# Head variances from one more product of the query Gram matrix, the masked kv written straight out of PSUM, and two waits for GpSimd

### Which function is being tuned?

```python
qkv = xn @ Wqkv.T + bqkv              # xn: layer norm of x; 32 heads of 8 features
a = einsum('bthd,bshd->bhts', q, k)   # no softmax: ctx = q (k^T v)
ctx = einsum('bhts,bshd->bthd', a, v)
mean = ctx.mean(over tokens and the 8 features of a head)
var = ((ctx - mean) ** 2).mean(over the same)
attn = ((ctx - mean) * rsqrt(var + eps) * gn_w + gn_b) @ out_w.T + out_b
# second branch: token mixing, 9 paths of 64 hidden features, one path chosen per token
h = einsum('bsd,pdm->bspm', xmix, W1) + b1
paths = einsum('bspm,pmd->bspd', h, W2) + b2
out = x + attn + layernorm(xn + paths[argmax(tanh(xmix @ Wo1 + bo1) @ Wo2 + bo2)]) * gamma + beta
```

### Which lines change?

The products G Wq^T and G Wv^T were made together in four calls of 512 columns, and the query part was then multiplied by Wq again (four calls of 129 columns) to give Wq G Wq^T by head block. Now G Wv^T is made alone (`gram_values`), and Wq G (`query_grams`) in calls of 256 columns, with the query bias as a 257th column. kv^T times that gives a 128x257 product for each chunk (`maps`), whose last column is the bias part of the means. VectorE multiplies it elementwise by the map kv^T Wq and sums each row, for the variances, and sums the map times the token sums, for the means. `means` and `quadratic_form` fall away. The map is made after `hidden_split(5)` instead of after `hidden_split(8)`.

VectorE now adds the mean parts to kv inside its PSUM bank and masks each chunk out of the bank into SBUF on its own. The scores and the output row also stay in PSUM. Low part 0 on GpSimd waits for `path_biases`, low part 5 for `outw_scaled`. ScalarE makes high parts 3 and 4 before `choices(1)`. `attention_low(1)` moves behind `row_added(3)`. Some PSUM banks of `ffn` and `attention` are exchanged. The diff is cut: declarations of tiles and semaphores are left out, and the form of `choose`.

```diff
         bank = [ctx.enter_context(nc.psum_tensor(f"ps_bank{i}", [P, 512], F32)) for i in range(8)]
         ps_t = [bank[0], bank[1]]
-        ps_ffn = [bank[p % 2] for p in range(PAIRS)]
+        ps_ffn = [bank[i] for i in (6, 0, 6, 0)]
         ps_ffn_end = bank[4]
         ps_gram = bank[2]
         ps_turned = bank[4]
         ps_row = bank[2]
-        ps_gram_qv = [bank[4], bank[2]]
+        ps_gram_v = bank[4]
+        ps_query = bank[2]
         ps_kv = bank[3]
-        ps_query = bank[4]
-        ps_quad = bank[2]
-        ps_small = bank[3]
-        ps_attn = [bank[i] for i in (6, 5, 6, 5)]
-        ps_attn_end = bank[0]
+        ps_square = [bank[2], bank[3]]
+        ps_small = bank[3][:, GT - 4 * DC:GT]
+        ps_attn = [bank[i] for i in (1, 5, 1, 5)]
+        ps_attn_end = bank[6]
         ps_chain = bank[4]
         ps_value = bank[7]
         ps_mask = bank[7]
...
             w2_low(1)
             w2_low(2)
             w2_low(3)
+            pool.wait_ge(path_bias_ready, 1)
             hidden_low(0)
             hidden_low(1)
             hidden_low(2)
             hidden_low(3)
             hidden_low(4)
             head_pow()
+            pool.wait_ge(scaled_ready, 1)
             hidden_low(5)
             hidden_low(6)
...
                 act.wait_ge(spread_done, 1)
                 nc.scalar.activation(sum_rows[:, :], ps_chain[:, 0:D], ACT.Copy).then_inc(sum_rows_ready, 1)
 
-            def copy_queries_values():
-
-                for m in range(DC):
-                    act.wait_ge(gram_qv_done, m + 1)
-                    nc.scalar.activation(gram_qv[:, m, :, 0:P],
-                                         ps_gram_qv[m][:, :].rearrange("p (a n) -> p a n", n=P),
-                                         ACT.Copy).then_inc(gram_qv_ready, 1)
-
-            def query_products():
+            def copy_values():
+
+                act.wait_ge(gram_v_done, 1)
+                nc.scalar.activation(gram_v[:, :, :, 0:P], ps_gram_v[:, :].rearrange("p (c m n) -> p c m n", c=DC, n=P),
+                                     ACT.Copy).then_inc(gram_v_ready, 1)
+
+            def copy_queries():
 
                 act.wait_ge(query_done, 1)
-                nc.scalar.activation(query_gram[:, :, :],
-                                     ps_query[:, 0:DC * (P + 1)].rearrange("p (c n) -> p c n", n=P + 1),
-                                     ACT.Copy).then_inc(query_ready, 1)
+                nc.scalar.activation(query_gram[:, :, 0:D], halves(ps_query), ACT.Copy).then_inc(query_ready, 1)
 
             def gram_lower():
                 act.wait_ge(gram_turned, 1)
...
 
             def residual_kept_tile(p, t):
 
-                act.wait_ge(x_row_ready, p + 1)
+                act.wait_ge(x_row_ready, PAIRS)
                 if t == 0:
                     act.wait_ge(out_ready, p - 1)
                 elif p == PAIRS - 1:
...
             bias(1)
             bias(2)
             bias(3)
-            copy_queries_values()
+            copy_values()
+            copy_queries()
             hidden_high(0)
             attention_high(1)
-            query_products()
             bias(4)
             hidden_high(1)
             router(1)
+            turned_map()
             hidden_high(2)
             bias(5)
             bias(6)
-            choices(1)
             hidden_high(3)
             hidden_high(4)
+            choices(1)
             bias(7)
             bias(8)
             tokens_kept(0)
             hidden_high(7)
             tokens_kept(1)
             hidden_high(8)
-            turned_map()
             hidden_high(9)
             residual_kept(0)
             output_matrix()
...
                 for c in range(DC):
-                    nc.vector.tensor_copy(gram_qv[:, c, :, P], ps_gram[:, D + (P + 1) * c:D + (P + 1) * c + 1]
-                                          .to_broadcast([P, 2 * DC]))
+                    nc.vector.tensor_copy(gram_v[:, c, :, P], ps_gram[:, D + (P + 1) * c:D + (P + 1) * c + 1]
+                                          .to_broadcast([P, DC]))
 
...
-                    last = nc.vector.scalar_tensor_tensor(kv_full[:, c, :], mean_value[:, chunk(c)], key_sum[:, c:c + 1],
-                                                          ps_kv[:, (P + 1) * c:(P + 1) * c + P], ALU.mult, ALU.add)
+                    block = ps_kv[:, (P + 1) * c:(P + 1) * c + P]
+                    after["kv", c] = done(nc.vector.scalar_tensor_tensor(block, mean_value[:, chunk(c)],
+                                                                         key_sum[:, c:c + 1], block, ALU.mult, ALU.add))
+                for c in range(DC):
+                    block = ps_kv[:, (P + 1) * c:(P + 1) * c + P]
+                    dve.wait_ge(dve_done, after["kv", c])
+                    nc.vector.tensor_tensor(kv[:, c, :], block, head_mask, ALU.mult).then_inc(kv_ready, 1)
+
+            def feature_means():
+
+                dve.wait_ge(mapT_ready, 1)
+                for c in range(DC):
+                    last = nc.vector.scalar_tensor_tensor(mean_terms[:, c, :], ps_chain[:, D * c:D * (c + 1)], 1.0 / S,
+                                                          sum_rows[:, :], ALU.mult, ALU.mult,
+                                                          accum_out=mean_part[:, c:c + 1])
                 link(last)
-                nc.vector.tensor_tensor(kv[:, :, :], kv_full[:, :, :],
-                                        head_mask.rearrange("p (o n) -> p o n", o=1).to_broadcast([P, DC, P]),
-                                        ALU.mult).then_inc(kv_ready, 1)
-
-            def query_columns():
-
-                dve.wait_ge(query_ready, 1)
-                nc.vector.tensor_copy(q_cols[:, :, 1], bq_col)
-                nc.vector.scalar_tensor_tensor(q_cols[:, :, 0], query_gram[:, :, P], 1.0 / S, bq_col, ALU.mult,
-                                               ALU.add).then_inc(q_cols_ready, 1)
-
-            def feature_means():
-                dve.wait_ge(means_done, 1)
-                nc.vector.tensor_copy(ctx_cols[:, :, :], ps_small[:, DC:3 * DC].rearrange("p (c n) -> p c n", n=2))\
-                    .then_inc(means_ready, 1)
+                for c in range(DC):
+                    last = nc.vector.tensor_scalar(ctx_mean[:, c:c + 1], ps_square[c][:, D:D + 1],
+                                                   mean_part[:, c:c + 1], None, ALU.add)
+                last.then_inc(means_ready, 1)
+                for c in range(DC):
+                    nc.vector.tensor_copy(ctx_bias[:, c:c + 1], ps_square[c][:, D:D + 1])
 
             def quadratic():
 
-                dve.wait_ge(quad_done, 1)
-                for c in range(DC):
-                    last = nc.vector.scalar_tensor_tensor(quad[:, c, :], ps_quad[:, chunk(c)], 1.0,
-                                                          kv[:, c, :], ALU.mult, ALU.mult,
-                                                          accum_out=square_sum[:, c:c + 1])
-                after["quad"] = done(last)
+                dve.wait_ge(mapT_ready, 1)
+                for c in range(DC):
+                    last = nc.vector.scalar_tensor_tensor(quad[:, c, :], ps_square[c][:, 0:D], 1.0 / S, mapT[:, c, :],
+                                                          ALU.mult, ALU.mult, accum_out=square_sum[:, c:c + 1])
+                last.then_inc(quad_ready, 1)
 
             def deviations():
 
                 dve.wait_ge(avg_done, 1)
-                nc.vector.tensor_copy(head_avg[:, :], ps_small[:, 3 * DC:4 * DC])
-                link(nc.vector.tensor_tensor(dev[:, :], ctx_mean, ps_small[:, 3 * DC:4 * DC], ALU.subtract))
-                after["dev"] = done(nc.vector.tensor_tensor(dev[:, :], dev[:, :], dev[:, :], ALU.mult))
+                nc.vector.tensor_tensor(head_dev[:, :], ctx_bias[:, :], ps_small[:, 2 * DC:3 * DC], ALU.subtract)
+                after["dev"] = done(nc.vector.tensor_tensor(dev[:, :], ctx_mean[:, :], ps_small[:, 2 * DC:3 * DC], ALU.subtract))
 
             def feature_spread():
-                dve.wait_ge(dve_done, max(after["dev"], after["quad"]))
-                nc.vector.scalar_tensor_tensor(second[:, :], square_sum[:, :], 1.0 / S, dev[:, :], ALU.mult,
-                                               ALU.add).then_inc(second_ready, 1)
+                dve.wait_ge(dve_done, after["dev"])
+                dve.wait_ge(quad_ready, 1)
+                dve.nop(nofuse=True)
+                for c in range(DC):
+                    last = nc.vector.tensor_scalar(second[:, c:c + 1], dev[:, c:c + 1], dev[:, c:c + 1],
+                                                   square_sum[:, c:c + 1], ALU.mult, ALU.add)
+                last.then_inc(second_ready, 1)
 
             def head_variance():
                 dve.wait_ge(var_done, 1)
-                nc.vector.tensor_scalar(head_var[:, :], ps_small[:, 4 * DC:5 * DC], EPS, None, ALU.add)\
```

(142 more changed lines are left out.)

### Where does the old version spend its time?

One profiled execution on the slowest core, in us unless ns is written; L12 is line 12 of the kernel. 1 busy time (PEld: TensorE's weight loads), 2 busy tenths in 40 slices (PEclk: granted clock), 3 DMA queues, 4 the chain that ended last, 5 costly groups with the idle time before them and its releaser, 6 DMA issues.

```text
span 66.5 us, 1154 instructions; the slowest of 8 cores (65.5 to 66.5 us)
## 1 busy us (share of the span) xinstructions
PE 61.7 (93%) x377; PEld 51.2 (77%) x377; DVE 51.0 (77%) x153; ACT 37.9 (57%) x69; POOL 26.6 (40%) x33
## 2 busy tenths in 40 slices
PE   2999898899999999999999999999999999999920
PEld 1333496889889884489889788799989999999910
DVE  3537398899999976992775999598997899397850
ACT  0440359998947799697896098899439044102000
POOL 3104747750000009607087029739949820040300
PEclk9999999999999999999999999999999999999999
DMA  0898199988993000000000000000000005400224
GB/s 0 133 285 224 46 268 352 259 272 216 331 313 119 3 10 0 0 0 0 0 5 0 0 0 0 0 10 0 0 0 0 0 0 168 149 9 0 84 91 145
DMA packets 3030, 5.80 MB, mean 87 GB/s; under 512 B 448, under 2 KB 2496, under 8 KB 2896
## 3 DMA queue, kind: packets, MB, share of 16 engines
q1 hardware_dynamic: 2416, 5.13, 26.8%
q10 hardware_dynamic: 576, 0.52, 2.5%
q0 software_dynamic: 32, 0.07, 0.4%
HBM read 4.68 MB, written 1.05 MB: 86 GB/s over the span
## 4 chain that ended last, share of the span: by engine, by line
PE 75%; DVE 8%; DMA 5%; POOL 4%; ACT 1%; issue 1%; DVEq 1%; POOLq 0%; ACTq 0%
PE ps_bank L976 25%; PE ps_bank L1059 13%; DMA x_sb<-x 5%; PE ps_bank L1151 5%; PE ps_bank L1040 4%; PE ps_bank L1020 4%; PE ps_bank L1046 4%; PE ps_bank L1043 4%; POOL x_rstd L293 3%; PE ps_bank L990 3%; PE ps_bank L1073 2%; DVE x_stats L590 2%; PE ps_bank L1008 2%; PE ps_bank L1167 1%; PE ps_bank L1162 1%
## 5 line engine op out<-in xcount | busy, mean ns | idle before, releaser
L315 POOL TENSOR_TENSOR hm_lo<-hm,hm_hi 128x512 fp32r<-128x512 f32 (+1 forms) x10 | 13.2, 1337 | 9.5 <-ACT hm_hi L428 9.4
L976 PE MATMUL ps_bank<-w_hi,hm_hi 128*128 128x256 f32 x40 | 11.5, 291 | 0.0
L1059 PE MATMUL ps_bank<-xm,w_sb 128*128 128x256 f32 x40 | 9.7, 383 | 0.0
L976 PE MATMUL ps_bank<-w_lo,hm_hi 128*128 128x256 f32 x32 | 9.0, 280 | 0.0
L976 PE MATMUL ps_bank<-w_hi,hm_lo 128*128 128x256 f32 x32 | 9.0, 280 | 0.0
L1059 PEld LDWEIGHTS ps_bank<-xm,w_sb 128*128 128x128 f32 x40 | 7.1, 190 | 1.0 <-DVE xm L618 0.2
L680 DVE SCALAR_TENSOR_TENSOR hm<-chosen,late_sb,ps_bank 128x512 f32<-128x512 bf16 (+1 forms) x10 | 7.0, 739 | 1.1 <-ACT chosen L396 1.0
L976 PEld LDWEIGHTS ps_bank<-w_hi,hm_hi 128*128 128x128 f32 x40 | 7.5, 188 | 0.4 <-POOL hm_lo L315 0.3
L1220 PE MATMUL ps_bank<-warm 128*128 128x512 bf16 x16 | 6.1, 564 | 1.2 <-DVE warm L864 1.2
L320 POOL TENSOR_TENSOR w_lo<-w_sb,w_hi 128x256 fp32r<-128x256 f32 x4 | 2.8, 727 | 10.6 <-ACT w_last L416 10.6
L330 POOL TENSOR_TENSOR z_rstd<-z_var,minus_half 128x2 f32<-128x2 f32 x4 | 2.8, 690 | 9.4 <-DVE z_var L827 6.6
(11 more groups left out here) (139 smaller groups left out, 141.5 us busy)
## 6 DMA issues: line engine op xcount, KB each, us to landing
w_sb<-w SPq DMA_DIRECT2D x2, 640.0 KB, 8.5
attn_w_sb<-attn_w SPq DMA_DIRECT2D x1, 1280.0 KB, 9.2
late_sb<-late SPq DMA_DIRECT2D x1, 896.0 KB, 11.6
x_sb<-x ACTq DMA_DIRECT2D x4, 128.0 KB, 4.9
x_sb<-x SPq DMA_DIRECT2D x4, 128.0 KB, 4.7
out<-x_sb SPq DMA_DIRECT2D x2, 256.0 KB, 3.1
out<-x_sb SPq DMA_DIRECT2D x4, 128.0 KB, 1.8
early_sb<-early POOLq DMA_DIRECT2D x1, 73.0 KB, 4.4
```

Source lines behind the costliest of these rows:

```text
L315: nc.gpsimd.tensor_tensor(hm_lo[g][0:r, j, :], hm[0:r, j, :], hm_hi[g][0:r, j, :].bitcast(F32), ALU.subtract).then_inc(hm_lo_ready, 1)
L976: return mm(ps, lhs, rhs, start=False, stop=False, skip_group_check=True)
L1059: last = mm(ps_h[n][:, toks], w1_sb[:, c, chunk(j)], xm[:, c, GT * g + PT * first:GT * g + PT * (first + pairs)], start=(c == 0), stop=(c ...
```

### How fast was the old version?

| what | value |
|---|---|
| median of 3 runs | 68.86 us (68.61 to 77.05) |
| the profiled execution | 68.27 us |
| its span, slowest core | 66.5 us (cores 65.5 to 66.5) |
| PE busy | 61.7 us, 93% of the span |
| DVE (VectorE) busy | 51.0 us, 77% |
| ACT (ScalarE) busy | 37.9 us, 57% |
| POOL (GpSimd) busy | 26.6 us, 40% |
| chain that ended last | PE 75%, DVE 8%, DMA 5%, POOL 4% |

### Did it help?

The edit saved 1.0% of the run time.

| | before | after |
|---|---|---|
| median beside each other | 68.73 us (4 runs) | 67.88 us (67.86 to 67.94, 4 runs) |
| profiled execution | 68.27 us | 67.86 us |
| its span, slowest core | 66.5 us | 66.1 us |

The ratio of after to before is 0.9899, 95% interval 0.9873 to 0.9926: about 1% or 0.7 us faster, clear of the noise and within 2%. In some executions, one of before here (77.05 us), a die or both show a lower granted clock and the time is 6 to 9 us longer, and the ratios and the times of the experiments leave them out. Of the other three runs of before the median is 68.61 us. Each experiment was timed beside runs of before on its own chip; for the first three and the last these are 15 runs with a median of 68.47 us.

What follows compares the result with a forecast made beforehand. TensorE's matmul work was taken as the bound: 0.86 us less work, less 0.2 for waits, gives about 0.65 to 0.7 us. From an undisturbed 68.6 us it predicted 67.9 us, range 67.3 to 68.7.

Steps and rivals of the forecast that it cites:

- The count of the matmuls: TensorE, Gram products to second layer: groups of 5.16 us shrink or go, 4.30 us replace them, 0.86 us less to do.
- The allowance of 0.2 us for waits: TensorE loses 0.2 us of the 0.86 to waits: about 0.1 for kv and another 0.1 at hidden chunk 9.
- The 0.1 us for kv: New products, one hidden chunk after keys and values, wait about 0.1 us for kv, masked in two parts.
- the 0.1 us allowed for hidden chunk 9: Hidden chunk 9 waits 0.1 us for mask 5, now behind wider sums over 256 columns on VectorE.
- The rest of the TensorE list just shifts: TensorE's other work only moves in time; no gain or loss was counted for it.
- The low parts as the second limit: Low parts 3 and 4, ending at 42.03, would block an earlier second layer; early high parts bring them about 2.5 us sooner.
- The waits of GpSimd mostly take collisions off VectorE, which is off the path: GpSimd's waits lie in its idle time and mostly spare VectorE, off the path, collisions; no size given.
- The other side: Longer VectorE list delays chunk 9 and head variance by over 1.5 us; second layer and output row wait, ending near 69.6 us.

Runs made afterwards that it cites:

- the first three and the last: Changed kernel: new products twice, 1.0038; high parts 3, 4 back behind choices, 1.0017; 32 unused bytes ahead of map's tiles (last), 0.9907. Kernel before, only high parts moved: 1.0249.

### Why was the prediction right in its sum, and where its terms were off?

**Main cause.** TensorE has 0.8 us less to do between the Gram products and the second layer, and the low parts that the second layer needs, less than 0.1 us ahead of its first matmul before (42.03 against 42.11), now come early enough to let it start sooner. With the two new products made twice the same stretch grew by 0.86 us, from 16.64 to 17.50, and the kernel took 68.5 to 69.0 us and not 67.9. By the change the stretch fell from 17.44 to 16.64 us. With ScalarE's high parts 3 and 4 put back behind the choices, 0.64 of these 0.80 us were lost again. From the second layer to its end TensorE took 0.23 us more, so a core gains 0.57 us by the traces; the timed ratio gives 0.7, with 0.2 to either side.

**The count of the matmuls** (5.16 us out, 4.30 in, 0.86 net): right to 0.07 us, waits aside. The product of the Gram matrix with the value weights and that of the query weights with it took 3.51 us where 3.44 was forecast, the map 0.86 as forecast. The new pair took 0.87 us where it was made a second time, and 0.99 in its own place.

**The allowance of 0.2 us for waits** was mis-sized as a sum. The 0.1 us for kv was there: 0.13 on the new pair, all of it at its first product, behind the first half of kv. Of the 0.1 us allowed for hidden chunk 9, which follows VectorE's mask 5, at most 0.05 came (its first group took 0.62 us, before 0.57), and the trace marks no wait there. But two other groups became shorter, which no term had: hidden chunk 6, now behind the map and not behind the means, began with 0.46 us where it had 0.57, and the head average took 0.12 where it had 0.22. With the 0.07 us of the matmul count, the loss against the 0.86 us was 0.06 and not 0.2, and the stretch gained 0.80.

**"The rest of the TensorE list just shifts"** is the step that failed: the forecast put the work behind the stretch at no change. From the second layer to TensorE's end the stretch grew by 0.23 us. None of it is a wait; matmuls of the same shape start farther apart. On the slowest cores the first 24 attention matmuls took 2.90 us and not 2.81, the other 24 took 2.71 and not 2.63, the second layer's groups between them some 0.04 more. With the map's tiles moved by 32 bytes the first 24 took 2.78 to 2.80 on seven cores of eight, so their place in SBUF is the cause there. For the other 0.13 us no run shows a cause; the exchanged PSUM banks and the moved low part of the tokens were not tried alone. The two errors, a gain 0.15 us larger than forecast in the one stretch and a loss of 0.23 in the other that no term had, nearly cancelled by luck: 0.57 us by the traces where 0.65 to 0.7 was forecast, and a median of 67.88 us where 67.9 was.

**The low parts as the second limit** (they ended just before the second layer began and would have blocked an earlier start): right, and it mattered more than its place in the text. They ended at 39.97 us and not at 42.03, 2.1 us sooner where about 2.5 was forecast. With the high parts put back behind the choices the second layer waited for GpSimd, the stretch took 17.28 us and the kernel 68.4 to 68.7 us, a ratio to before of 1.0017. Of the 0.80 us, 0.64 pass on only through this order. Whether the order wins anything by itself was not seen clean: in the kernel before it ran into the collisions told next.

**"The waits of GpSimd mostly take collisions off VectorE, which is off the path"** is only half of it. VectorE is off the path as long as it collides with nothing. The kernel before with the high parts moved, and nothing else, took 70.0 to 70.2 us, 2.5% more than before: two VectorE operations of 36 elements on each partition took 1.13 and 1.19 us, each held up by a low part on GpSimd, and TensorE waited 1.41 us for them. The prediction did not speak of the scores that stay in PSUM, nor of why `attention_low(1)` moves. The scores in PSUM gain nothing of their own that a trace shows, as their operations take 0.20 us in either place when nothing blocks them; they keep the early low parts from costing more than they bring. With the scores alone put back in SBUF, each of the three cores on which a low part started 0.03 to 0.11 us ahead of such an operation lost 1.0 us, more than the 0.64 that the order brings. With scores in PSUM and early high parts in the kernel before, the collisions moved on to the next two-input operations (0.99 us for two columns, and 1.57 for `attention_low(1)` where it had 1.22), and it ran 1.7% slower than before. Which of the two cost more was not separated. The Trainium skill, page SBUF — State Buffer, section "SBUF: two separate sides", says the same in general: VectorE and GpSimd share one pair of ports, a VectorE operation with two SBUF inputs contends for it with a GpSimd operation that reads SBUF, and whoever starts first holds it for the whole instruction. These traces agree, in both orders of the start. Where the low part started at 38.60 and the operation of 36 elements at 38.65, the operation took 1.29 us; where the operation started at 39.27 and the low part at 39.28, it took 0.20, and the pair of low parts 2.59 where 2.52 is usual. The two explicit waits of GpSimd were not taken out in a run, so what they are worth by themselves stays open.

**The other side** named in the prediction, a longer VectorE list delaying chunk 9 and the head variance by over 1.5 us to 69.6, did not come: the second layer started without a wait, and the output row 3.39 us behind it, as before. But a delay of that size did come in the kernel before with the high parts moved, 1.73 us in the stretch, from blocked operations and not from the length of the list.

### What carries over to other kernels?

Where one engine is busy from end to end, take work out of its list, count it by rows of the same shape, and then look for the partner that ended just ahead of it: that one has to come earlier by the same amount, or most of the gain stays there. Before moving such a partner, list what it will now run beside; on VectorE, look for operations with two SBUF inputs beside any GpSimd work, however small, and keep one of the inputs in PSUM, as the scores here. One part of such a change tried alone can be slower than no change, and says little on the whole.

### What did the runs show of the hardware that was not expected?

- The cost of a collision did not follow the size of the VectorE operation: 128x36 and 128x2 operations took 1.0 to 1.3 us beside low parts of 1.27 us, and 0.16 to 0.20 alone. Whether it happens hangs on hundredths of a microsecond and differed between cores of one execution.
- The spacing of equal matmuls depends on where their operands lie in SBUF: 32 bytes more ahead of the map's tiles took 24 matmuls from between 2.86 and 2.92 us to between 2.78 and 2.80 on seven cores, and left the eighth at 2.87. By the kernels' lists of tiles these started at 32 past a multiple of 64 bytes before the change, after it at a multiple of 64. The rest of the slowdown, 0.08 us in the other 24 and some 0.04 in the second layer, was not isolated; the PSUM banks and the place of the tokens' low part changed too.
- One chip of the runs granted TensorE less than full clock in some stretches, 0.81 from 30 to 34 us on cores 4 to 7, at neither of its two levels of 1.2 and 2.4 GHz, and the kernel before took 71.02 us there and 68.5 on another. The Trainium skill, page TensorE: Matmul & The Clock Gate, section "Seeing it yourself", describes such a state, a peak-current limiter that takes a whole die to 13/16 once three of its cores run dense matmuls. 13/16 is 0.8125, and the 0.81 agrees, as does that each die had it in stretches of its own. The condition alone does not tell when: with all eight cores at work, most executions elsewhere kept a mean granted clock of 0.99 to 1.00 on every core.
